# Self attention's stacked queries written straight from the projection by column tiles instead of through a round trip in memory, with the loads of the self stage in another order

## The diff under test

The projection is made per pair of heads: the same 32 columns of `Wq` are multiplied into three column tiles of the array, so that the three 32-row blocks of `qst` come out of one bank (48 matmuls, 32 weight columns by 256 moving columns, in place of 8 of 128 by 256). ScalarE adds the bias and writes the 96 rows, VectorE subtracts to make the low block, ScalarE writes the odd head's copy by a per-partition scale of 0 or 1 (`of_head`), VectorE masks the even head's in place. `scratch_q`, `q_hl`, the eight transfers through it and the zeroing of `qst` are gone. Beside it: `xT` is loaded in two halves, Wk between them; six small loads of biases and gains become one (`cols`); `Wv` moves ahead of the cross weights, and the bias of the values has a semaphore of its own; `relative(0)` to `relative(6)` stand earlier on TensorE and ScalarE; `r_sb` has three places instead of two; the first store of the relative term stands behind all `kst` transfers; the second half of the cross weights is loaded in four parts of 256 KB at steps 4, 6, 8 and 10 instead of two of 512 KB at 5 and 7; `x` and `b_o` are loaded at step 11 instead of 4, `xb_o` after the loop; and the warming matmuls at the start are 7 instead of 9.

```diff
 R_PLACES = 4
+R_RING = 3
 QUADS = H // 4
 BIG = 3.0e38
...
 
 LN_EXP_TABLES = 6
-WARM_START = 9
+WARM_START = 7
 
 
...
     S_BANKS, MISC, PT_BANK, O_BANK = (0, 1), 2, 3, 4
     K_BANK, V_BANK, KT_BANK = 5, 6, 7
-    PREP_Q, PREP_K, PREP_V, C_BANKS = (0, 4), (1, 2), (3, 1), (7, 0, 3, 4)
+    PREP_Q, PREP_K, PREP_V, C_BANKS = (0, 4, 5, 6), (1, 7), (3, 1), (0, 4, 7, 3)
...
-        sp.dma_start(x_t[:], io["xT"].rearrange("(c p) n -> p c n", p=P)).then_inc(x_in, 16)
+        tokens = io["xT"].rearrange("(c p) n -> p c n", p=P)
+        sp.dma_start(x_t[:, :, 0:NQ], tokens[:, :, 0:NQ]).then_inc(x_in, 16)
         sp.dma_start(w_self[:, 0], io["Wq"].rearrange("(c p) n -> p c n", p=P)).then_inc(wq_in, 16)
-        for n, name in enumerate(("bq_col", "bk_col")):
-            sp.dma_start(bias_qk[:, n, :], io[name]).then_inc(bqk_in, 16)
+        sp.dma_start(cols[:], io["cols"]).then_inc(cols_in, 16)
         sp.dma_start(w_self[:, 1], io["Wk"].rearrange("(c p) n -> p c n", p=P)).then_inc(wk_in, 16)
+        sp.dma_start(x_t[:, :, NQ:S], tokens[:, :, NQ:S]).then_inc(x_rest_in, 16)
         sp.dma_start(rel, io["rel8"]).then_inc(rel_in, 16)
         for i in range(CT // 2):
             src = io["ctx"].rearrange("(p i t) n -> i p t n", p=P, t=2)[i]
             sp.dma_start(c_in[:, 2 * i:2 * i + 2, :], src).then_inc(ctx_in[i], 16)
+        sp.dma_start(w_self[:, 2], io["Wv"].rearrange("(c p) n -> p c n", p=P)).then_inc(wv_in, 16)
         w_halves = io["xWkv"].rearrange("(c p) (kv hf n) -> hf kv p c n", p=P, kv=2, hf=2)
-        sp.dma_start(stage_0[:, 0], w_halves[0, 0]).then_inc(w_in[0][0], 16)
-        for n, name in enumerate(("lat_g_col", "lat_b_col", "ctx_g_col", "ctx_b_col")):
-            sp.dma_start(gains[:, n, :], io[name]).then_inc(gains_in, 16)
-        sp.dma_start(w_self[:, 2], io["Wv"].rearrange("(c p) n -> p c n", p=P)).then_inc(wv_in, 16)
-        sp.dma_start(bv, io["bv"].rearrange("(a n) -> a n", a=1).broadcast_to([P, D])).then_inc(wv_in, 16)
-
-
-        for c in range(KC):
-            sp.wait_ge(q_lo, c + 1)
-            sp.dma_start(scr_q[:, c * P:(c + 1) * P, :].rearrange("t p n -> p t n"), q_hl[:, :, c, :].bitcast(F32)).then_inc(qscr_out, 16)
-        sp.dma_start(stage_0[:, 1], w_halves[0, 1]).then_inc(w_in[0][1], 16)
+        sp.dma_start(stage_0[:, 0], w_halves[0, 0]).then_inc(w_in[0], 16)
+
+
+        sp.dma_start(bv, io["bv"].rearrange("(a n) -> a n", a=1).broadcast_to([P, D])).then_inc(bv_in, 16)
+        sp.dma_start(stage_0[:, 1], w_halves[0, 1]).then_inc(w_in[1], 16)
         sp.dma_start(cos[:], io["cos"].rearrange("(p t) f -> p t f", p=P)).then_inc(trig_in, 16)
-        sp.dma_start(sin[:, :, 1, :], io["sin"].rearrange("(p t) f -> p t f", p=P)).then_inc(trig_in, 16)
-        sp.wait_ge(qscr_out, 16 * KC)
-        sp.wait_ge(q_zero, 1)
-        for r, part_q in enumerate(PARTS_Q):
-            for a in range(2):
-                r0 = r * HP + a * DH
-                src = scr_q[part_q].rearrange("(pr a d) n -> a d pr n", a=2, d=DH)[a]
-                sp.dma_start(qst[r0:r0 + DH, :, a, :].bitcast(F32), src).then_inc(q_in, 16)
+        sp.dma_start(sines, io["sin"].rearrange("(p t) f -> p t f", p=P)).then_inc(trig_in, 16)
 
 
...
-            sp.dma_start(dst, r_sb[:, mm % 2, :, first:last]).then_inc(r_out[mm % 2], 16)
+            sp.dma_start(dst, r_sb[:, mm % R_RING, :, first:last]).then_inc(r_out[mm % R_RING], 16)
 
 
         sp.wait_ge(k_lo, KC)
         for r, part_k in enumerate(PARTS_K):
-            if r == STACK - 1:
-                relative_out(0)
             for j in range(P // HP):
                 dst = kst[r * HP:(r + 1) * HP].rearrange("x (c j) n -> x j c n", j=P // HP)[:, j]
                 sp.dma_start(dst.bitcast(F32), k_hl[j * HP:(j + 1) * HP, part_k].bitcast(F32)).then_inc(k_in, 16)
+        relative_out(0)
         for mm in range(NM):
             if mm + 1 < NM:
                 relative_out(mm + 1)
-            if mm == 4:
+            if mm in (4, 6, 8, 10):
+
+                kv_, c = divmod((4, 6, 8, 10).index(mm), KC)
+                sp.wait_ge(clo_done, CT // 2)
+                sp.dma_start(stage_1[:, kv_, c], w_halves[1, kv_][:, c]).then_inc(w1_in[kv_][c], 16)
+            if mm == 11:
                 sp.dma_start(x[:], io["x"].rearrange("(t p) n -> p t n", p=P)).then_inc(xo_in, 16)
                 sp.dma_start(b_o[:], io["bo"].rearrange("(a n) -> a n", a=1).broadcast_to([P, D])).then_inc(xo_in, 16)
-                sp.dma_start(xb_o[:], io["xbo"].rearrange("(a n) -> a n", a=1).broadcast_to([P, D])).then_inc(bo2_in, 16)
-            if mm in (5, 7):
-
-                kv_ = (5, 7).index(mm)
-                sp.wait_ge(clo_done, CT // 2)
-                sp.dma_start(stage_1[:, kv_], w_halves[1, kv_]).then_inc(w_in[1][kv_], 16)
-            sp.wait_ge(r_out[mm % 2], 16 * (mm // 2 + 1))
+            sp.wait_ge(r_out[mm % R_RING], 16 * (mm // R_RING + 1))
             if mm >= 3:
...
 
         sp.wait_ge(ttr_done, N)
         sp.dma_start(w_q[:], io["xWq"].rearrange("(c p) n -> p c n", p=P)).then_inc(wq2_in, 16)
+        sp.dma_start(xb_o[:], io["xbo"].rearrange("(a n) -> a n", a=1).broadcast_to([P, D])).then_inc(bo2_in, 16)
...
-        pool.wait_ge(q_zero, 1)
         pool.wait_ge(rel_in, 16)
         link = make_link(pool, rel_link)
...
 
         split_keys_weights(0)
         pool.wait_ge(trig_in, 32)
-        pool.tensor_scalar(sin[:, :, 0, :], sin[:, :, 1, :], -1.0, None, ALU.mult).then_inc(sin_done, 1)
+        pool.tensor_copy(sin[:, :, 1, :], sines).then_inc(sin_done, 1)
+        pool.tensor_scalar(sin[:, :, 0, :], sines, -1.0, None, ALU.mult).then_inc(sin_done, 1)
 
         def keys(i):
...
         for _ in range(WARM_START):
             pe.matmul(ps[:, MISC, 0:P], ident[:], ident[:], start=True, stop=True)
 
+        def project_queries(pr):
+
+            heads = slice(pr * HP, (pr + 1) * HP)
+            if pr >= 4:
+                pe.wait_ge(q_lo, pr - 3)
+            for k in range(KC):
+                for r in range(STACK):
+                    mm = pe.matmul(ps[r * HP:(r + 1) * HP, PREP_Q[pr % 4], pr // 4 * NQ:(pr // 4 + 1) * NQ], w_self[:, 0, k, heads], x_t[:, k, 0:NQ],
+                                   start=(k == 0), stop=(k == KC - 1))
+            mm.then_inc(q_mm, 1)
+
         pe.wait_ge(x_in, 16)
         pe.wait_ge(wq_in, 16)
-        for c in range(KC):
-            for k in range(KC):
-                mm = pe.matmul(ps[:, PREP_Q[c], 0:NQ], w_self[:, 0, k, c * P:(c + 1) * P], x_t[:, k, 0:NQ],
-                               start=(k == 0), stop=(k == KC - 1))
-            mm.then_inc(q_mm, 1)
+        for pr in range(PAIRS // 2):
+            project_queries(pr)
         pe.wait_ge(wk_in, 16)
+        pe.wait_ge(x_rest_in, 16)
         for c in range(KC):
             for k in range(KC):
                 mm = pe.matmul(ps[:, PREP_K[c], :], w_self[:, 1, k, c * P:(c + 1) * P], x_t[:, k, :], start=(k == 0), stop=(k == KC - 1))
             mm.then_inc(k_mm, 1)
+        for pr in range(PAIRS // 2, PAIRS):
+            project_queries(pr)
 
         def values_self(tp):
...
 
             pe.wait_ge(c_norm, 2 * i + 2)
             if C_BANKS[i] in PREP_Q:
-                pe.wait_ge(q_lo, KC)
+                pe.wait_ge(q_lo, 4 + PREP_Q.index(C_BANKS[i]) + 1)
+            if C_BANKS[i] in PREP_K:
+                pe.wait_ge(k_lo, PREP_K.index(C_BANKS[i]) + 1)
             if C_BANKS[i] in PREP_V:
                 pe.wait_ge(v_done, PREP_V.index(C_BANKS[i]) + 1)
...
                     mm = pe.transpose(ps[:, C_BANKS[i], o:o + P], c_in[:, 2 * i + t, c * P:(c + 1) * P], ident[:])
             mm.then_inc(c_mm, 1)
-
-        pe.wait_ge(wv_in, 32)
-        values_self(0)
-        pe.wait_ge(ident_done, 2)
-        turn_context(0)
-        values_self(1)
-        turn_context(1)
 
         def products(i, kv_, bank, done, chunks):
...
             first, n_cols, _ = self_r(n)
 
             pe.wait_ge(r_done, n)
+            if qt == 0:
+                pe.wait_ge((q_even, q_odd)[h % 2], h // 4 + 1)
             pe.matmul(ps[:, MISC, 0:n_cols - first], qst[0:ROWS, h // 2, h % 2, qt * P:(qt + 1) * P], rel_x[0:ROWS, first:n_cols],
                       start=True, stop=True).then_inc(r_mm, 1)
...
 
 
+        pe.wait_ge(wv_in, 16)
+        values_self(0)
+        pe.wait_ge(rel_done, 1)
+        relative(0)
+        values_self(1)
+        relative(1)
+        turn_context(0)
+        relative(2)
+        turn_context(1)
+        relative(3)
+        pe.wait_ge(q_lo, PAIRS)
         keys(0)
-        pe.wait_ge(q_in, 16 * 2 * STACK)
-        pe.wait_ge(rel_done, 1)
-        pe.wait_ge(k_lo, KC)
-        relative(0)
-        values(0, (0,))
-        relative(1)
-        values(0, (1,))
+        relative(4)
         turn_context(2)
-        relative(2)
+        values(0)
+        relative(5)
+        turn_context(3)
         keys(1)
-        relative(3)
-        turn_context(3)
+        relative(6)
         values(1)
         keys(2)
```

(166 more changed lines are left out.)

14 lines of the change are left out of this document (6 added, 8 removed), and 3 rows, old and new, of the table NAMES.

## What the kernel has to compute

```python
Q = (q @ Wq + bq).reshape(b, s, h, d).transpose(0, 2, 1, 3)      # h = 16 heads, d = 16
K = (q @ Wk + bk).reshape(b, s, h, d).transpose(0, 2, 1, 3)
V = (q @ Wv + bv).reshape(b, s, h, d).transpose(0, 2, 1, 3)
scores = jnp.einsum('bhid,bhjd->bhij', Q, K) / jnp.sqrt(jnp.asarray(d, q.dtype))
rel_emb = rel_table[rel_idx]
scores = scores + jnp.einsum('bhid,ijd->bhij', Q, rel_emb)
attn = jax.nn.softmax(scores, axis=-1)
ctx = jnp.einsum('bhij,bhjd->bhid', attn, V)
...
return ctx @ Wo + bo
...
x = _layernorm(x + _L0_attn_ref(x, ...), axis=-1)
x = _layernorm(x + _L0_xattn_ref(x, ctx_1024, ...), axis=-1)
x = _layernorm(x + _L0_ffn_ref(x, ...), axis=-1)
```

## The kernel as it stood

| | before |
|---|---|
| time, three runs | 261.66, 263.23, 273.17 us, median 263.23 |
| profiled execution | 264.26 us; span of its slowest core (core 3) 262.1 us |
| cores of that execution | 254.1 to 262.1 us, granted clock 0.949 to 0.980 |
| busy | PE 234.9 us (90%), VectorE 187.8 (72%), ScalarE 127.3 (49%), GpSimd 92.8 (35%) |
| chain that ended last | PE 70%, DMA 9%, VectorE 7%, issue 7% |

### One profiled run, no edit

One profiled execution on the slowest core, in us unless ns is written; L12 is line 12 of the kernel. 1 busy time (PEld: TensorE's weight loads), 2 busy tenths in 40 slices (PEclk: granted clock), 3 DMA queues, 4 the chain that ended last, 5 costly groups with the idle time before them and its releaser, 6 DMA issues.

```text
span 262.1 us, 5009 instructions; the slowest of 8 cores (254.1 to 262.1 us)
## 1 busy us (share of the span) xinstructions
PE 234.9 (90%) x1744; PEld 170.7 (65%) x1744; DVE 187.8 (72%) x393; ACT 127.3 (49%) x278; POOL 92.8 (35%) x99
## 2 busy tenths in 40 slices
PE   6866997959999899999989999999999998997980
PEld 5535765838867577787866655666667665885860
DVE  2367475827688888537669799998979778657664
ACT  1173655925788955533564353443433334023581
POOL 6515372010911402110364334366523316600360
PEclk9999799995999999999999999988889999999997
DMA  5999966798898631300000000439980000000001
GB/s 147 283 203 226 228 178 182 142 199 217 214 251 221 216 113 12 148 3 0 4 0 3 1 0 3 148 56 120 198 196 0 3 0 4 0 0 3 0 0 40
DMA packets 21047, 25.95 MB, mean 99 GB/s; under 512 B 3744, under 2 KB 17792, under 8 KB 21024
## 3 DMA queue, kind: packets, MB, share of 16 engines
q1 hardware_dynamic: 19408, 22.50, 33.4%
q0 software_dynamic: 1616, 3.15, 7.4%
HBM read 20.40 MB, written 6.55 MB: 103 GB/s over the span
## 4 chain that ended last, share of the span: by engine, by line
PE 70%; DMA 9%; DVE 7%; issue 7%; ACT 3%; POOL 2%; SPq 1%; DVEq 0%; ACTq 0%; POOLq 0%
PE ps L671 16%; PE ps L894 11%; PE ps L874 10%; PE ps L737 6%; PE ps L903 3%; PE ps L922 3%; PE ps L837 3%; DMA scratch_q<-q_hl 3%; PE ps L700 3%; DMA w_self<-in_Wq 2%; PE ps L751 2%; PE ps L725 2%; DMA scratch_r<-r_sb 2%; DMA qst<-scratch_q 2%; PE ps L718 2%
## 5 line engine op out<-in xcount | busy, mean ns | idle before, releaser
L1207 ACT ACTIVATE probs<-ps 128x512 f32<-128x512 f32 x64 | 35.6, 598 | 47.8 <-PE ps L874 47.8
L1464 DVE TENSOR_SCALAR probs<-probs 128x512 f32<-128x512 f32 x64 | 42.3, 673 | 11.5 <-ACT probs L1207 11.4
L529 POOL TENSOR_TENSOR key<-rot_a,rot_b 128x512 f32<-128x512 f32 x16 | 21.0, 1311 | 83.4 <-DVE rot_b L1323 74.2
L894 PE MATMUL ps<-probs,val 128*64 128x256 f32 x256 | 36.2, 407 | 0.0
L874 PE MATMUL ps<-q,k_h 64*128 64x256 f32 x256 | 32.3, 311 | 0.8 <-ACT probs L1207 0.8
L874 PEld LDWEIGHTS ps<-q,k_h 64*128 64x128 f32 x256 | 22.9, 193 | 12.5 <-issue 12.5
L671 PE MATMUL ps<-w_hi,c_hi 128*128 128x512 f32 x64 | 28.6, 447 | 0.7 <-DVE c_lo L377 0.5
L1351 DVE CUSTOM_DVE_ANT_0 sc<-ps,bias 128x512 f32<-128x512 f32 x32 | 21.7, 682 | 10.2 <-issue 5.0
L584 POOL TENSOR_TENSOR acc_p<-acc_p,probs 128x512 f32<-128x512 f32 x15 | 19.3, 1289 | 27.2 <-DVE probs L1464 27.2
L671 PE MATMUL ps<-w_lo,c_hi 128*128 128x512 f32 x64 | 26.1, 407 | 0.0
L671 PE MATMUL ps<-w_hi,c_lo 128*128 128x512 f32 x64 | 26.0, 407 | 0.0
(11 more groups left out here) (180 smaller groups left out, 470.9 us busy)
## 6 DMA issues: line engine op xcount, KB each, us to landing
scratch_r<-r_sb SPq DMA_DIRECT2D x12, 384.0 KB, 3.3
bias<-scratch_r SPq DMA_DIRECT2D x8, 384.0 KB, 4.4
stage<-in_xWkv SPq DMA_DIRECT2D x4, 512.0 KB, 8.4
bias<-scratch_r SPq DMA_DIRECT2D x8, 256.0 KB, 4.8
kst<-k_hl SPq DMA_DIRECT2D x12, 128.0 KB, 4.1
moe_up<-in_upT POOLq DMA_DIRECT2D x4, 352.0 KB, 6.6
ctx_in<-in_ctx SPq DMA_DIRECT2D x4, 256.0 KB, 7.1
scratch_r<-r_sb SPq DMA_DIRECT2D x4, 256.0 KB, 6.7
```

The source lines that it names most:

```text
L529: pool.tensor_tensor(key[:, i % 2], rot_a[:].rearrange("p h a d -> p h (a d)"), rot_b[:].rearrange("p h a d -> p h (a d)"), ALU.add).then_ ...
L894: mm = pe.matmul(ps[a * XD:(a + 1) * XD, XO_BANKS[p % 2], 0:NQ], val[:, 2 * j + kk, h * XD:(h + 1) * XD], probs_2[:, (2 * d + a) % PROBS, ...
L1207: act.activation(probs_2[:, b % PROBS], ps[:, b % S_RING, :], ACT.Exp, scale=XD ** -0.5).then_inc(exp2_done, 1)
L1464: dve.tensor_scalar(probs_2[:, b % PROBS], probs_2[:, b % PROBS], CLIP_HI, CLIP_LO, ALU.min, ALU.max).then_inc(clip_done, 1)
```

## Forecast, written ahead of the run

The prediction took transfers to bound the prologue, with a further loop stall behind a 512 KB load on a saturated queue. Sum: 263.2 - 4 - 1 + 2 - 4 = about 256 us; predicted 256.0 us, range 250.5 to 261.5.

## On the chip

The kernel now needs 1.5% more time.

| | before | after |
|---|---|---|
| median of five runs | 263.59 us | 266.98 us |
| ratio, 95% interval | | 1.0154, 1.0088 to 1.0219 |
| mean span of the eight cores, profiled execution | 258.0 us | 262.2 us |
| first score matmul of the loop, mean of the cores | 38.0 us | 43.8 us |
| 32nd and last score matmul, mean of the cores | 99.8 us | 105.8 us |

What follows compares the result with a forecast made beforehand.

Steps and rivals of the forecast that it cites:

- the round trip: Prologue: queries leave at 12.31 us, 7.04 us to memory, 5.05 us back, four issues between; its 14.4 us not all gain.
- The prologue's idle time: Before the loop: of an estimated 6 us of TensorE idle time, 4 us were expected to go.
- mostly beside TensorE's work: Prologue: ScalarE and VectorE get about 5 us more each, expected to run mostly while TensorE works.
- The rival that I named: Prologue: longer ScalarE-VectorE hand-over delays keys and context split, loop starts no earlier, stall only moves: 264 us; no separate chance.
- The start, 1 us sooner: Very start of the kernel: 1 us to go, as xT and Wq need 512 instead of 768 KB.
- TensorE's added work, 2 us: Query projection: 48 column-tiled matmuls in threes take 4 to 7 us against 3.77 us for eight: 2 us more.
- The stall in the loop, 4 of 6 us with its clock: Loop: 3.77 us bias wait behind a 512 KB weights load, plus 2.4 us of low clock; 4 us counted as gain.
- The sum: Whole kernel: 263.2 - 4 - 1 + 2 - 4 = about 256 us.

## Review

### Why the prediction was wrong

I had forecast 256 us, 7 us less than before: 4 us less idle time of TensorE ahead of the self attention loop, 1 us from an earlier start, 2 us more work of TensorE, and 4 us less in a stall of the loop with the low clock behind it. The kernel took 266.98 us, 1.5% more (interval 0.9 to 2.2%). The range missed it, and the direction was wrong.

**The main cause.** The change removes the round trip through memory, and lays a new wait of TensorE in its place. TensorE's order has the sixth matmul of the relative term, then a turn of the context, the keys of the second piece, and the seventh matmul, which needs ScalarE's copy of the sixth. ScalarE has that copy behind the split of the last context pair, which needs VectorE's gain of that pair, which stands behind VectorE's rotation of the keys, which needs those very keys of TensorE. So TensorE can't begin the seventh until its own keys have gone through VectorE and ScalarE: 3.3 us of idle time at 34 us, on all eight cores (on core 0, from 34.0 to 37.4 us, TensorE is busy 0.13 us, ScalarE 0.89, the DMA engines not at all, and VectorE 2.74, with this very chain), and 1.4 us more because the twelve matmuls behind it ran mostly at 1.2 GHz instead of 2.4 GHz (4.38 us in place of 2.98; granted clock 0.53 to 0.56 from 38.5 to 42.2 us). With that one copy moved ahead of the split, and nothing else altered, the loop started at 39.1 instead of 43.8 us, and the kernel took 260.23 us, 0.9926 of the time before (0.9882 to 0.9969). This order accounts for 4.7 of the 5.8 us by which the loop started later. Without it the slowest core, which the metric goes by, gains a little; the mean span of the cores is still 1.3 us above that of the kernel before (256.6 against 255.3 us).

**The prologue's idle time: 4 us were to go. This is the step that failed.** I had the round trip right (7.04 and 5.05 us, with five issues between them and not four), and took it for granted that what waits for a transfer is free once the transfer is gone. TensorE's idle time up to the first score was 9.0 us before and 8.9 after, in the mean of the cores: nothing went. The waits for transfers did go (on one core 3.6 us for the bias of the values and 1.2 for the queries), but waits for ScalarE of 3.6, 1.6 and 1.2 us stood there instead of 0.6. With the one copy moved, the idle time was 5.6 us, 3.4 less than before: the size of the term was near, and one place in an order took it all. I had counted the new operations of ScalarE and VectorE and called them "mostly beside TensorE's work", without following one of them through the three orders of issue. All the lines that this needed were in the diff. The rival that I named, that the loop would start no earlier because of the longer hand-over, has the right place, but it puts the cost on the number of operations; moving one copy took most of it away with every operation still there.

**The start, 1 us sooner.** Near: with 512 instead of 768 KB ahead of it, the projection began 0.7 us sooner in the mean of the cores (5.66 instead of 6.36 us), with 2 us between the cores of one execution. On one core the keys' projection then waited 1.5 us for the other half of the tokens, a wait that it did not have before.

**TensorE's added work, 2 us.** Sized too low: it was 5.0 us, from 3.1 to 8.1 us of projection in the mean of the cores. Two things went into the error. The trace shows two records for each of these fp32 matmuls, and I set the 48 matmuls of the change against rows that count records: the 32 records that gave the price are 16 matmuls, four side by side, and at their pace 48 matmuls of twice the columns in threes come to 8.6 us, not to 4 to 7. And the wide projection, four matmuls and eight records, was read on a core where it took 3.77 us; it took 1.97 us on the quickest, and no run shows why. At the quicker pace a wide matmul takes 1.97 / 4 = 0.49 us, and three tiles side by side, 256 columns each, take 7.3 / 16 = 0.46 us. The Trainium skill, "TensorEngine Tiling (Array Packing)", Overview, says that the array can be set up as independent tiles; the trace agrees, as 48 matmuls in a row at 0.46 us each would have taken 22 us by estimate.

As the changed kernel stands, this added work of TensorE is not what holds the loop back: with half of these matmuls left out, the loop started at 43.7 us, no sooner, on six cores with a granted clock of 0.956 to 0.967, and the time of TensorE turned into waits for ScalarE and VectorE and, early on, for the context's load. With the copy moved it may be: the idle time is then 3.4 us below that of before and the loop still starts 1.1 us later, which would fit a projection that takes 5 us more. This was not run.

**The stall in the loop, 4 of 6 us with its clock.** The size was right, the cause was wrong, and so the gain did not come: the loop took 62.0 us, and 61.8 before. I had blamed a 512 KB load of weights, and the change cuts it in four and moves it. What mattered is the load beside it: a bias of 1 KB, read 128 times from one row in memory to fill 128 partitions. It stood at step 4 before, with a second one like it, and stands at step 11 after, alone, and the stall moved with it, from about 54 to about 87 us. With this load filled from 128 different rows, the same bytes, the loop of the changed kernel took 58.0 instead of 62.0 us and the kernel 263.0 us; with both such loads filled so in the kernel before, the weights' loads untouched, its loop took 58.0 instead of 61.8 us and it took 256.1 against 261.0 us, ratio 0.9854 (0.9775 to 0.9934). With the loop's loads put back to their places of before, the changed kernel took 265.0 us and its loop 60.6 instead of 62.0 us: the reordering itself gained nothing. The Trainium skill, "DMA: Bandwidth & Descriptors", Rules for kernel authors, warns of an outermost zero-stride dimension of fewer than 16 copies, which confines a transfer to that many engines; this one has 128 copies outermost, so it is not that case, and the cost was there all the same.

**The sum.** With both causes taken out, the copy moved and the row not repeated, the changed kernel took 256.0 us, the figure forecast, against 261.0 us of the kernel before on that chip, 0.9844 (0.9774 to 0.9915). That is no confirmation: the kernel before without its repeated rows took 256.1 us in the same comparison, so what the rewritten projection is worth beside that is nearly nothing. That the sum of my terms and this figure agree is chance.

**What stays open.** Why a repeated row holds the transfers is open, and so is whether the distance in memory or the count of readers does it. Filling the bias from other rows also changed the tensor that is read, and no run takes the two apart. The last 1.1 us of the later start (39.1 against 38.0 us) are within what such a mean moved by without any change ahead of the loop, 1.3 us. Why the same records of the wide projection last 379 ns on one core and 634 on another, at a granted clock of 1.00, is not known. The difference of 1.8 us behind the loop is no effect of the change: the kernel before without its repeated rows took 156.4 us there, as the changed kernel did, and the 158.2 us belong to the one execution before whose clock was 0.82 to 0.84 on four cores from 180 to 200 us.

### What to carry to other kernels

When a change takes a transfer out of a chain and lays the operations out anew on several in-order engines, follow each wait of the busiest engine through the other engines' orders, back to what starts it; where the path comes back to work which that same engine does just before, the whole hand-over is idle time, and no count of busy microseconds shows it. A window in which no engine is full and the DMA share is low is the sign of such a loop. When a price is taken from a trace, count in its rows what the kernel issues, and read the same piece on several cores: here one fp32 matmul is two records, and the same piece took 1.97 to 3.75 us. And before blaming the largest transfer in front of a late one, swap the sources of its small neighbours: here loads of 128 KB made the stall that I had put on one of 512 KB.

### What the runs showed of the hardware

- A load of 128 KB that reads one 1 KB row 128 times cost the loop 4 us beyond the same load from 128 rows (62.0 against 58.0 us); it landed in 9.1 against 6.2 us on core 0. Moved, it took its stall along.
- Three column tiles of 32 columns each, streaming the same 256 columns in fp32, took 0.46 us a group (7.3 us for 16 groups), and one matmul of 128 columns by 256 took 0.49 us where the four went fastest (1.97 us).
- Each of these fp32 matmuls leaves two records in the trace: 4 issued are 8, 48 are 96.
- Eight records of the same wide matmuls took 1.97 us on one core and 3.75 on another of one execution, with a granted clock of 1.00 shown for both.
- A wait of 3.3 us of TensorE was followed by a granted clock of 0.53 to 0.56 from 38.5 to 42.2 us, 1.4 us lost at 1.2 GHz; removing the wait gave both back.
